# Two graph-attention layers: other landing places for the adjacency matrix, another order of the first loads, and a norm spread over more tiles

**Profiler page.** How to read it: one execution, slowest core, us unless ns; L and a number is a source line. 1 busy time by engine, 2 the same in 40 slices (tenths; PEclk the granted TensorE clock), 3 DMA queues, 4 the chain that set the end, 5 groups by cost and what they waited for, 6 DMA issues and landing times.

```text
span 431.3 us, 5526 instructions
## 1 busy us (share of the span) xinstructions
PE 410.6 (95%) x1817; PEld 254.5 (59%) x1817; DVE 337.6 (78%) x619; ACT 342.2 (79%) x436; POOL 61.6 (14%) x85
## 2 busy tenths in 40 slices
PE   7899999999999898999989999999999999999991
PEld 5787888788878686864444444444444444444440
DVE  2898898989889797887695767676767999899264
ACT  2788889889898878798697777878787998999165
POOL 1000020303021101040300000000000006545232
PEclk9999999999999999999999999999999999999997
DMA  7999999999999999400000000000000000000011
GB/s 264 396 406 410 408 408 408 410 407 409 408 410 398 393 366 386 165 2 0 0 0 1 2 0 0 0 0 2 0 0 2 0 0 2 26 24 24 24 49 53
DMA packets 26941, 71.82 MB, mean 167 GB/s; under 512 B 2329, under 2 KB 11807, under 8 KB 26911
## 3 DMA queue, kind: packets, MB, share of 16 engines
q1 hardware_dynamic: 26896, 71.44, 43.1%
q10 hardware_dynamic: 14, 0.00, 0.0%
HBM read 69.34 MB, written 2.10 MB: 166 GB/s over the span
## 4 chain that ended last, share of the span: by engine, by line
PE 77%; DMA 9%; DVE 6%; ACT 4%; issue 2%; POOL 1%; SPq 0%; POOLq 0%; DVEq 0%; ACTq 0%
PE banks L1145 27%; PE banks L1103 20%; PE banks L1158 19%; DMA store<-in_adj 6%; PE banks L1090 5%; DMA adj_sb<-in_adj 2%; DVE mask L712 2%; DVE ring L857 2%; PE banks L1118 1%; PE banks L1075 1%; PE banks L1179 1%; DMA x_sb<-in_x 1%; ACT x_sb L491 1%; ACT ring L523 1%; PE banks L1136 1%
## 5 line engine op out<-in xcount | busy, mean ns | idle before, releaser
L1145 PE MATMUL banks<-ring,feats_all 128*128 128x512 f32 x300 | 129.3, 592 | 1.2 <-DVE ring L857 1.2
L1103 PE MATMUL banks<-ring,feat 128*128 128x512 f32 x512 | 125.9, 397 | 0.5 <-ACT ring L479 0.4
L857 DVE SCALAR_TENSOR_TENSOR ring<-ring,store 128x1536 f32<-128x1536 f32 x65 | 94.4, 1492 | 40.5 <-ACT ring L523 40.2
L523 ACT ACTIVATE ring<-grow_a,minus,fac 128x1536 f32<-128x1536 f32 x64 | 92.8, 1453 | 23.7 <-PE banks L1145 22.2
L1103 PEld LDWEIGHTS banks<-ring,feat 128*128 128x128 f32 x512 | 93.5, 188 | 19.5 <-DVE feat L773 0.5
L1145 PEld LDWEIGHTS banks<-ring,feats_all 128*128 128x128 f32 x300 | 56.8, 190 | 72.8 <-issue 64.8
L1158 PE MATMUL banks<-deep_ring,feats_all 128*128 128x512 f32 x180 | 78.7, 593 | 0.0
L470 ACT COPY store<-banks 128x2048 uint16<-128x2048 uint16 x31 | 57.8, 1866 | 21.4 <-PE banks L1090 21.4
L479 ACT CAST ring<-store 128x1024 fp32r<-128x1024 uint8 x62 | 63.3, 1049 | 1.1 <-PE banks L1103 0.4
L1158 PEld LDWEIGHTS banks<-deep_ring,feats_all 128*128 128x128 f32 x180 | 33.6, 190 | 39.3 <-issue 38.7
L857 DVE SCALAR_TENSOR_TENSOR deep_ring<-deep_ring,store 128x1536 f32<-128x1536 f32 x30 | 51.1, 1746 | 4.7 <-ACT deep_ring L523 4.7
(11 more groups left out here) (150 smaller groups left out, 293.6 us busy)
## 6 DMA issues: line engine op xcount, KB each, us to landing
store<-in_adj SPq DMA_DIRECT2D x78, 512.0 KB, 12.6
adj_sb<-in_adj SPq DMA_DIRECT2D x50, 512.0 KB, 12.5
x_sb<-in_x SPq DMA_DIRECT2D x4, 512.0 KB, 7.5
out_x<-y SPq DMA_DIRECT2D x5, 256.0 KB, 2.1
out_x<-y SPq DMA_DIRECT2D x6, 128.0 KB, 2.0
store<-in_L_gnn_W_fc SPq DMA_DIRECT2D x1, 64.0 KB, 1.9
store<-in_L_gnn_W SPq DMA_DIRECT2D x1, 64.0 KB, 1.9
store<-in_L_gnn_b_fc ACTq DMA_DIRECT2D x2, 0.5 KB
```

What stands on the lines that cost most here:

```text
L523: nc.scalar.activation(to, source, ACT.Relu, bias=minus1[:, :], scale=fac[:, j:j + 1]).then_inc(excess_ready, 1)
L857: nc.vector.scalar_tensor_tensor(out=r, in0=r, scalar=1.0, in1=m, op0=ALU.add, op1=ALU.mult).then_inc(weights_ready, 1)
L1103: last = nc.tensor.matmul(acc[:, g % 2, :], feat[:, 2 * q + b, part, :], ring1[:, n, b * GROUP * P:(b + 1) * GROUP * P], start=(q == 0 and ...
L1145: ins = nc.tensor.matmul(acc_of(g), feats(j), ring[u][c][:, at_:at_ + BANK], start=j == 0, stop=last)
```

**Starting point.**

| | before |
|---|---|
| time, median of 3 runs (lowest to highest) | 432.0 us (431.87 to 432.43) |
| the profiled execution's own time, and its span | 433.12 us, 431.3 us |
| TensorE (PE) busy | 410.6 us, 95% of the span |
| VectorE (DVE) busy | 337.6 us, 78% |
| ScalarE (ACT) busy | 342.2 us, 79% |
| read from HBM | 69.34 MB |

**Computes.**

```python
def layer0(X, A):                                  # _L0_gnn_ref
    H = X @ W_fc + b_fc
    scores = (H @ w_att[:d])[:, None] + (H @ w_att[d:])[None, :] + b_att
    scores = where(A > 0, scores, -1e9)
    return softmax(scores, axis=1) @ H

def layer1(x, adj):                                # _L1_gnn_ref
    h = x @ W
    e = (h @ a[:D, 0])[:, None] + (h @ a[D:, 0])[None, :]
    e = where(e > 0, e, 0.01 * e)
    return elu(softmax(where(adj > 0, e, -1e12), axis=1) @ h)

x = layernorm(x + layer0(x, adj))
x = layernorm(x + layer1(x, adj))
```

**Patch.** Three things change.

- The landing places within `store`. The whole rows of a group stay open one step longer, through the step that fills its first quarter. After that there are, for each of the two groups, two places of two tiles by two quarters (quarters 2 and 3), one of four tiles by quarter 1, and one of four tiles by quarter 3 that is open in the group's last step alone. A whole-row place takes 4096 bytes in each partition in one run, a place of two tiles and two quarters takes two runs of 2048, and a place of four tiles and one quarter takes four runs of 1024.
- The first loads. The two weight matrices are issued by ScalarE's queue ahead of its small loads, and SyncE's queue begins with `x`.
- The last norm of layer one within stage two. On VectorE `shifts1`, `total` and `hold`, `find_bad`, `shift_features` go from after tiles 5, 6, 8, 7 to after tiles 6, 8, 10, 11; on ScalarE `norm1`, `exps`, `grow_out` go from after tiles 5, 7, 8 to after 7, 10, 13; TensorE's `spread_sources` goes from 6 to 10. `PLAIN` goes from 5 to 6, so twelve tiles instead of ten are written out ahead of the loop.

```diff
-PLAIN = 5
+PLAIN = 6
-SLOTS = 20
+def places():
+    rows = [(t, 1, 0, QUARTERS) for t in range(TILES - 2 * GROUP, TILES)]
+    rest = []
+    for first in (TILES - 2 * GROUP, TILES - GROUP):
+        rest += [(first, 2, 2, 2), (first + 2, 2, 2, 2), (first, GROUP, 1, 1), (first, GROUP, 3, 1)]
+    return rows + rest
+
+PLACES = places()
+SLOTS = 4 + len(PLACES)
 
 def slot_units(s):
     if s < 4:
         return {(s, c) for c in range(QUARTERS)}
-    if s < 12:
-        return {(TILES + s - 4, c) for c in range(QUARTERS)}
-    g, c = divmod(s - 12, QUARTERS)
-    return {(TILES + GROUP * g + t, c) for t in range(GROUP)}
+    first, tiles, quarter, quarters = PLACES[s - 4]
+    return {(TILES + t, c) for t in range(first, first + tiles) for c in range(quarter, quarter + quarters)}
 
-def slot_open(s, k):
+def slot_open(s, k, t):
     if s < 4:
         return True
-    if s < 12:
-        return k // QUARTERS < GROUPS - 2 + (s - 4) // GROUP
-    g, c = divmod(s - 12, QUARTERS)
-    first = QUARTERS * (GROUPS - 2 + g)
-    return first <= k <= first + c and k < STEPS - 1
+    first, _, quarter, quarters = PLACES[s - 4]
+    filled = k - QUARTERS * (first // GROUP)
+    if quarters == QUARTERS:
+        return filled <= 0
+    if quarter == 3:
+        return filled == 3 and (k < STEPS - 1 or t < 2)
+    return 1 <= filled <= quarter
...
         @block.sync
         def _(sp):
-            sp.dma_start(w0, w_fc).then_inc(w_landed, 16)
-            sp.dma_start(w1[:, 0:D], w_gat).then_inc(w_landed, 16)
...
         @block.scalar
         def _(act):
+            act.dma_start(w0, w_fc).then_inc(w_landed, 16)
+            act.dma_start(w1[:, 0:D], w_gat).then_inc(w_landed, 16)
             act.dma_start(a_rows[0:2, :], w_att.rearrange("(s d) -> s d", s=2)).then_inc(a_landed, 16)
...
                 first_share(j, j % 2)
                 if j == 2:
                     norm1(GROUPS - 2)
-                if j == 5:
+                if j == 7:
                     norm1(GROUPS - 1)
-                if j == 7:
+                if j == 10:
                     exps(1)
-                if j == 8:
-                    for g in range(NB, GROUPS):
-                        grow_out(g)
...
             for j in range(2 * PLAIN, TILES):
                 first_share(j, j % 2)
+                if j == 13:
+                    for g in range(NB, GROUPS):
+                        grow_out(g)
...
                 if j == 4:
                     statistics1(GROUPS - 1)
-                if j == 5:
+                if j == 6:
                     shifts1(GROUPS - 1)
-                if j == 6:
+                if j == 8:
                     total(GROUPS - 1)
                     hold(1)
-                if j == 7:
+                if j == 10:
+                    find_bad()
+                if j == 11:
                     shift_features(1)
-                if j == 8:
-                    find_bad()
...
-                if j == 6:
+                if j == 10:
                     for g in range(NB, GROUPS):
                         spread_sources(g)
```

More of the change, by code:

```diff
@@ L91, in pieces @@
         for t in range(GROUP):
-            held = {s: max(last.get(u, -1) for u in slot_units(s)) for s in range(SLOTS) if slot_open(s, k)}
+            held = {s: max(last.get(u, -1) for u in slot_units(s)) for s in range(SLOTS) if slot_open(s, k, t)}
             s = min(held, key=lambda s: (held[s], s))
@@ L193, in landing @@
                 return adj_sb[:, s, :]
[L194 to L198, removed]
+            first, tiles, quarter, quarters = PLACES[s - 4]
+            if tiles == 1:
+                return store[:, first, :].bitcast(I32)
+            return store[:, first:first + tiles, quarter * QW:(quarter + quarters) * QW].bitcast(I32)
         def shaped(i, ap):
-            return ap if plan[i][2] < 12 else ap.rearrange("p (a j) -> p a j", a=GROUP)
+            s = plan[i][2]
+            tiles = 1 if s < 4 else PLACES[s - 4][1]
+            return ap if tiles == 1 else ap.rearrange("p (a j) -> p a j", a=tiles)
         turned = banks[:, 0:4, :].rearrange("p b c -> p (b c)").bitcast(BF16).rearrange(
```

**After the run.** Change in run time: -0.60%.

The changed kernel takes 429.51 us (median of 6 runs, 429.06 to 430.35) against 432.22 us for the kernel before (431.79 to 432.91) in the same comparison: a ratio of 0.9940, 95% interval 0.9926 to 0.9953. It is faster by 2.7 us. Two parts of the change made that gain, in about equal shares: the longer runs (stretches of one partition's memory that are written without a gap) of the new landing places, and the later norm. The new order of the first loads made none of it that could be measured.

The account below looks back on a forecast made before the run. TensorE was taken to bound the kernel almost everywhere, keeping pace with the matrix's stream up to about 170 us. Landing places 1.5, start 0.8 and norm 1.2 sum to 3.5 us saved: 428.5 us, range 426.2 to 430.4.

Parts of the forecast that it names:

- the landing places: End of the matrix's stream: longer runs, and places waiting for two pieces instead of four, give back 1.5 us.
- the start: First loads: x issued first brings x and the stream about 0.9 us earlier; with later small attention loads, 0.8 us counted.
- the norm: Stage two: with layer one's last norm two tiles later, TensorE's 1.2 us stand behind ScalarE goes.
- the length of the runs in the landing places: From 150 to 160 us: engines do not starve, 1024-byte runs cost more; longer runs share the 1.5 us term.
- The stream's loss near its end: Around 150 to 160 us, with smaller dips on either side: the stream loses an estimated 3 to 4 us.
- TensorE's idle time from 160 to 170 us: Near the stream's end: beside 1.8 us idle from 140 to 150, only "a little more before 170".
- the waits: Landing places near the stream's end: waiting for two pieces instead of four helps give back the shared 1.5 us.
- the shift of the features ahead of tile 12: Stage two: ScalarE must wait for it, costing nothing, as TensorE still has nearly two tiles to sum.

**Why the prediction was right, and where it was wrong.**

The forecast was 428.5 us (426.2 to 430.4), the sum of 1.5 us from the landing places, 0.8 us from the start and 1.2 us from the norm. Measured were 429.51 us, 2.7 us less than the 432.22 of before. Direction and range held; one of the three terms did not. That the sum came within 1.0 us is in part luck: the term for the start was at least 0.8 us too high, the one for the norm too low by some 0.6 us.

**The main cause, first half: the length of the runs in the landing places.** A run is a stretch of one partition's memory that a load writes without a gap. It was read from the profile of before that the DMA engines did not starve in the dip (busy share 1.07 at 368 GB/s from 150 to 160 us) and so that pieces in runs of 1024 bytes cost more. That was right, and so was the size of 1.5 us: the new places alone took the kernel from 432.51 to 431.0 us (ratio 0.9966). Two figures on the way to it were off. The stream's loss near its end was put at 3 to 4 us; from 130 to 170 us it moved 398, 391, 368 and 380 GB/s in ten microseconds each, which against 409 GB/s is a loss of 2.4 us, and the new places gave 1.3 of them back. And TensorE's idle time from 160 to 170 us, called a little, was 1.6 us, nearly as much as the 1.8 us from 140 to 150. With the same places and waits but eight more pieces in runs of 1024 bytes it took 432.47 us beside 432.22 for the kernel before (1.0004), with the dip back: 343 GB/s from 155 to 160 us, where the new places had 405 and the kernel before 351. That variant also issues those pieces as two loads each, so it has eight loads more and reads the matrix in shorter stretches; its busy share of 1.07 says that the engines were working, not waiting for issues, and the kernel before, without these additional loads, shows the same dip.

The Trainium skill ("DMA: Bandwidth & Descriptors", Why small descriptors are slow) tells of a fixed overhead for each packet inside the DMA engine, and these traces agree in kind: 11807 packets under 2 KB before and 7710 with the new places, and from 155 to 160 us a busy share of 1.10 at 351 GB/s before and 1.03 at 405 with them. The same page (Specifications) puts the smallest transfer for full rate at 512 bytes; here loads that landed in runs of 1024 bytes brought the stream down to 343 GB/s with busy engines, and the measurement decides.

**A side reason that the runs did not bear out: the waits.** The prediction also counted on places whose next load waits for the conversions of two pieces instead of four. With the new places and the old, longer waits the kernel took 431.43 us, still a ratio of 0.9978 (0.9967 to 0.9988), and began stage two at 189.10 us, no later than with the new waits (189.20). The loads then were issued up to 2.5 us later (131.29 instead of 128.76 us), but the engines had enough queued to move 409 GB/s.

**The main cause, second half: the norm out of the way.** In the first tiles of stage two of the kernel before ScalarE stood 2.9 us for the shift of layer one's last norm, and TensorE then 1.2 us. Moved alone, the norm took the kernel from 432.51 to 430.71 us (0.9958). Stage two became 1.47 us shorter in the trace (139.54 for 141.01 us), both alone and in the whole change. The term of 1.2 us was a little small. In the trace TensorE was busy 139.78 of the 141.01 us before and all of the 139.54 us after, so its idle time of 1.2 us went and its instructions ran 0.2 us less; the rest of the 1.8 us stays open. The prediction also foresaw that ScalarE would wait for the shift of the features ahead of tile 12 without harm. It did, as the groups of the changed kernel's page show: ScalarE's features stand 1.8 us for the shifted sums (`nlow`), and TensorE's matmuls of stage two stand for nothing:

```profile
L1155 PE MATMUL banks<-ring,feats_all 128*128 128x512 f32 x300 | 129.1, 592 | 0.0
...
L528 ACT ACTIVATE feats_all<-x_sb,nlow,low 128x127 f32<-128x127 f32 x30 | 14.4, 480 | 1.8 <-DVE nlow L845 1.8
```

**The step that failed: the start.** The prediction gave 0.8 us to issuing x ahead of the two weight loads: x and the whole stream would come 0.9 us earlier, and the small loads, now later, would cost 0.1 of it. The loads of x and of the matrix were issued 0.9 us earlier, but x's transposes came 2.19 us later (7.92 instead of 5.73), because in TensorE's order they stand behind the weights' and the small loads' transposes, and those loads were now under way beside 1 MB of x and the first pieces of the matrix. The second weight load took 4.3 us from issue to landing instead of 1.9, and the last small load, issued 0.9 us later than before, landed at 7.7 us. With the old order of loads put back into the changed kernel the time was 429.37 us (0.9933, beside 0.9940 with the new order): on top of the other two parts the term was worth -0.3 us, give or take 0.8, and not the 0.8 us forecast.

The late transposes did not cost their 2 us either. The traces say why: stage one has two limits that lie close together. With the old start, computing was ready early and VectorE stood 3.8 us for landings from 125 to 176 us; stage one ended at 188.59. With the new start the stream was issued 0.9 us earlier, computing came 2 us later, VectorE stood 0.3 us for landings and TensorE was hardly ever idle from 140 to 170 us (29.79 of 30 us busy); stage one ended at 188.68. Which limit ends last changed, the end did not. On the kernel before, the new start alone measured 0.6 us faster (0.9984, 0.9975 to 0.9993), near the forecast; its trace doesn't locate the gain, and where it comes from stays open. It did not add to the gain of the new places.

The places (0.34%) and the norm (0.42%), each measured alone, make 0.76%; the whole gave 0.67% with the old start and 0.60% with the new one. These differences lie within the intervals of about 0.13% on either side of each. With the 0.16% of the new start alone the sum would be 0.92%, which is 0.3% above the whole: the start's gain is the part that got lost.

**What to carry to other kernels.**

Look at the DMA engines' busy share beside the GB/s before choosing a remedy. Here a share of 1.07 at 368 GB/s was cured by longer runs at the landing side, and shorter waits did little for it; a share of 0.95 at 325 GB/s, in the kernel with the new start alone, was a stream short of places. When loads are put in a new order, follow the first user of each load in the consuming engine's program order; issuing the big one first delayed the small ones that stand ahead of it there. And a stage in which a stream and a computing chain keep nearly equal pace can give back a head start of either, so price it by what the other one then waits for.

**What the runs showed of the hardware that was not expected.**

Small loads took longer beside large ones on another queue. In the changed kernel the weights, issued by ScalarE's queue at 0.75 and 1.20 us, took 3.0 and 4.3 us to land beside x on SyncE's queue. In the kernel before, on SyncE's queue ahead of x, they had taken 1.9 us each. The Trainium skill ("DMA: Bandwidth & Descriptors", Queues, rings and completion order) says that each DMA engine takes turns between the queues it has work for, packet by packet. The trace agrees in that they were not held back until x had landed: they landed at 3.74 and 5.51 us, the two loads of x beside them at 5.26 and 6.89. It also shows the price, 1.6 and 2.3 times as long as before.

From its first transposes of x on TensorE ran at the lower of its two levels (1.2 and 2.4 GHz) for some microseconds, before and after the change, and the granted share alone (last but two of the columns) would mislead there. Windows of the changed kernel, then of the kernel before:

```profile
5.00:10.00 5.00, 2.69 (x13) 2.46 (x13) 1.23 (x6) 0.58 (x1) 0.00 (x0) 0.74 1.05 401
10.00:15.00 5.00, 5.00 (x31) 4.95 (x32) 2.05 (x10) 1.00 (x3) 0.00 (x0) 0.57 1.06 372
```

```profile
5.00:10.00 5.00, 4.27 (x20) 4.24 (x21) 1.35 (x9) 0.65 (x2) 0.00 (x0) 1.00 1.03 342
10.00:15.00 5.00, 5.00 (x38) 4.93 (x37) 3.09 (x9) 2.50 (x6) 0.00 (x0) 1.00 1.04 383
```

By these rows the new start cost TensorE its clock: in the changed kernel it is recorded at the lower level from 7.45 to 14.27 us, after TensorE had stood twice. The instructions' own times show that the kernel before was no quicker. The first four transposes of x took 1.12 us in the kernel before, at a share of 1.00, and 1.11 us in the changed one. With the new landing places alone, which leave the first loads as they were, they took 0.66 us:

```profile
5.62 0.66 PE L1078 MATMUL banks<-ident,x_sb 128*128 128x128 f32 x4 [1.05 <-DMA x_sb<-in_x]
```

So both kernels had the lower level there, and the trace of the kernel before holds no record of the clock ahead of 12.7 us. The order of the first loads does not decide it: among the six traces with the old order these transposes took 1.11 or 1.12 us in four and 0.66 us in two. Nor did it show at the end of stage one: with the new places stage two began at 189.20 us after such a quick start and, with the old waits, at 189.10 after a slow one.

The late start of the changed kernel kept its size and did not grow: the first aggregation began 2.04 us later than before (28.72 for 26.68), the first transposes of x 2.19 us later.
